# A linear-attention and FFN layer on eight cores: another order of the first four tiles

## The edit

The beginning is put in another order. TensorE multiplies zeros (23 matmuls into the state bank) around the first two turnings of x. Values and FFN go slice by slice over all four tiles, tile 0's keys follow, and the first betas come behind them. Squares and head sums of two tiles are interleaved. The clip of tiles 0 to 3 goes from VectorE to GpSimd. x of tiles 2 and 3 waits for slices of Wv, x of tile 4 and the beta row for the first slice of Wk, tile 5's x comes behind the third turning of keys, and the bias row goes to GpSimd's queue ahead of Wk. At tile 4, half of its values precedes the scores of tile 0, and half of its FFN the context.

```diff
 def pe_program(pe):
+        pe.wait_ge(zeros_done, 1)
+        busy(16)
         pe.wait_ge(ident_done, 1)
         turn_x(0)
+        busy(4)
         turn_x(1)
-        slices("v", Wv, (0, 1), value_slice)
-        for t in range(2, LEAD):
-            xnT_ready(t)
-            project("v", Wv, t, 0)
-            project("v", Wv, t, 1)
-        slices("y", Wf, (0, 1), ffn_slice)
+        busy(3)
+        slices("v", Wv, (0, 1), 0, 4, value_slice)
+        turn_x(2)
+        slices("v", Wv, (0, 1), 4, 6, value_slice)
+        turn_x(3)
+        slices("v", Wv, (2,), 0, 6, value_slice)
+        slices("v", Wv, (3,), 0, 6, value_slice)
+        slices("v", Wv, (0, 1, 2, 3), 6, 8, value_slice)
+        slices("y", Wf, (0, 1), 0, 3, ffn_slice)
+        slices("y", Wf, (2, 3), 0, 3, ffn_slice)
+        slices("y", Wf, (0, 1, 2, 3), 3, 8, ffn_slice)
+        slices("k", Wk, (0,), 0, 8, key_slice)
         first_betas()
-        for t in range(2, LEAD):
-            project("y", Wf, t, 0)
-            project("y", Wf, t, 1)
-        slices("k", Wk, (0,), key_slice)
...
+        project("v", Wv, t, 0)
         scores(0)
-        project("v", Wv, t, 0)
         project("v", Wv, t, 1)
+        project("y", Wf, t, 0)
         context(0)
-        project("y", Wf, t, 0)
         project("y", Wf, t, 1)
 def act_program(act):
-        rstd_of(LEAD)
-        normalise(LEAD)
+        n = 0
+        square(("k", 0, 0), n)
+        square(("k", 0, 1), n + 1)
         beta_of(0, 0, LEAD * H)
+        for t in range(LEAD):
+            if t + 1 < LEAD:
+                square(("k", t + 1, 0), n + 2)
+            rk_of(t)
+            if t + 1 < LEAD:
+                square(("k", t + 1, 1), n + 3)
+            n += 2
+            if t == 1:
+                rstd_of(LEAD)
+                normalise(LEAD)
...
 def dve_program(v):
+        v.memset(sT[:, 0:512], 0.0).then_inc(zeros_done, 1)
...
+        for t in range(LEAD):
+            n += 2
+            guard(ssk, t, n, guard_k)
+            if t + 1 < LEAD:
+                head_sums(ssk, t + 1, n, 0)
+            key_factor(t)
+            keys(t)
+            if t + 1 < LEAD:
+                head_sums(ssk, t + 1, n + 1, 1)
+            if t == 0:
+                stats(LEAD)
+            if t == 1:
+                shift(LEAD)
...
 def pool_program(pool):
+        pool.dma_start(bias[:, :], fbi_hbm.broadcast_to([128, D])).then_inc(bias_landed, 16)
         for W, hbm, landed in ((Wk, wk_hbm, wk_landed), (Wq, wq_hbm, wq_landed)):
...
+        for t in range(LEAD):
+            pool.wait_ge(frees["y_ev"], 2 * t + 2)
+            pool.tensor_scalar(slot(outt, t, OS), slot(outt, t, OS), CLIP, -CLIP,
+                               ALU.min, ALU.max).then_inc(first_clipped, 1)
 def sp_program(sp):
-        for t in range(LEAD):
-            load(t)
+        load(0)
+        load(1)
+        sp.wait_ge(wv_landed[0], 16)
+        load(2)
+        sp.wait_ge(wv_landed[1], 16)
+        load(3)
+        sp.wait_ge(wk_landed[0], 16)
         sp.dma_start(bb[:, :], bb_hbm.broadcast_to([128, H])).then_inc(bb_landed, 16)
-        sp.wait_ge(wv_landed[NT - 1], 16)
         load(LEAD)
-        sp.dma_start(bias[:, :], fbi_hbm.broadcast_to([128, D])).then_inc(bias_landed, 16)
-        load(LEAD + 1)
-        turn_x(LEAD)
-        for t in range(LEAD):
-            turn_k(t)
+        turn_k(0)
+        turn_k(1)
+        turn_x(LEAD)
+        turn_k(2)
+        load(LEAD + 1)
+        turn_k(3)
         turn_q(0)
...
```

More of the change, by code:

```diff
@@ L75, in bank_tables @@
         first("v", "v_ev", t)
-    for t in range(2):
+    for t in range(LEAD):
         first("y", "y_ev", t)
+    first("k", "kh_done", 0)
     add(("b", 0), 7, "z_done", 1)
-    for t in range(2, LEAD):
-        first("y", "y_ev", t)
-    for t in range(LEAD):
+    for t in range(1, LEAD):
         first("k", "kh_done", t)
@@ L98, in bank_tables @@
             pair("q", "qh_done", t)
+            turn(("v", t, 0), "v_ev", 2 * t + 1)
             score(0)
-            pair("v", "v_ev", t)
+            turn(("v", t, 1), "v_ev", 2 * t + 2)
+            turn(("y", t, 0), "y_ev", 2 * t + 1)
             context(0)
-            pair("y", "y_ev", t)
+            turn(("y", t, 1), "y_ev", 2 * t + 2)
             pair("w", "w_add", 0)
@@ L237, in build_program @@
     clipped = new_sem("clipped")
+    first_clipped = new_sem("first_clipped")
+    zeros_done = new_sem("zeros_done")
     x_in = new_sem("x_in")
@@ L285, in turn_x, with slices @@
             ins.then_inc(bank_full, 1)
[L287 to L291, removed]
+        def slices(kind, W, tiles, d0, d1, there):
+            for di in range(d0, d1):
+                there(di)
                 for t in tiles:
@@ L303, in slices, with busy @@
                             ins.then_inc(bank_full, 1)
+        def busy(n):
+            for _ in range(n):
+                pe.matmul(pS[:, :], sT[:, 0:128], sT[:, 0:512], start=True, stop=True)
         def value_slice(di):
-            if di >= 4 and di - 2 < LEAD:
-                turn_x(di - 2)
             pe.wait_ge(wv_landed[di], 16)
@@ L423, in pe_program @@
             project("k", Wk, t, 1)
-        slices("q", Wq, (0,), query_slice)
+        slices("q", Wq, (0,), 0, 8, query_slice)
         for t in range(1, LEAD):
@@ L559, in act_program @@
         rstd_of(0)
+        xnT_evac(0)
         rstd_of(1)
-        xnT_evac(0)
         xnT_evac(1)
         rstd_of(2)
+        xnT_evac(2)
         rstd_of(3)
-        xnT_evac(2)
         xnT_evac(3)
@@ L569, in act_program @@
             v_evac(t, 1)
-        rstd_of(LEAD)
-        normalise(LEAD)
+        n = 0
+        square(("k", 0, 0), n)
+        square(("k", 0, 1), n + 1)
         beta_of(0, 0, LEAD * H)
+        for t in range(LEAD):
[8 more added lines that the diff above has]
+                normalise(LEAD)
+        square(("q", 0, 0), n)
+        square(("q", 0, 1), n + 1)
+        for t in range(LEAD):
+            if t + 1 < LEAD:
+                square(("q", t + 1, 0), n + 2)
+            rq_of(t)
+            if t + 1 < LEAD:
+                square(("q", t + 1, 1), n + 3)
+            n += 2
         rstd_of(LEAD + 1)
         normalise(LEAD + 1)
-        n = 0
-        for t in range(LEAD):
[L577 to L585, removed]
         t = LEAD
@@ L753, in mix @@
                 if j == 0:
-                    v.wait_ge(clipped, t + 1)
+                    if t < LEAD:
+                        v.wait_ge(first_clipped, t + 1)
+                    else:
+                        v.wait_ge(clipped, t - LEAD + 1)
                     if t == LAST:
@@ L771, in dve_program @@
         stats(0)
+        first_affine(0)
         stats(1)
-        first_affine(0)
         first_affine(1)
         stats(2)
+        first_affine(2)
         stats(3)
-        first_affine(2)
         first_affine(3)
@@ L783, in dve_program @@
             sign(i)
-        stats(LEAD)
-        shift(LEAD)
         v.wait_ge(bias_landed, 16)
-        for t in range(2):
+        for t in range(LEAD):
             ffn(t, 0)
             ffn(t, 1)
+        n = 0
+        head_sums(ssk, 0, n, 0)
         first_logits()
-        clip(0)
-        clip(1)
+        head_sums(ssk, 0, n + 1, 1)
+        for t in range(LEAD):
+            n += 2
+            guard(ssk, t, n, guard_k)
+            if t + 1 < LEAD:
+                head_sums(ssk, t + 1, n, 0)
+            key_factor(t)
+            keys(t)
+            if t + 1 < LEAD:
+                head_sums(ssk, t + 1, n + 1, 1)
[3 more added lines that the diff above has]
+                shift(LEAD)
+        head_sums(ssq, 0, n, 0)
+        head_sums(ssq, 0, n + 1, 1)
+        for t in range(LEAD):
+            n += 2
+            guard(ssq, t, n, guard_q)
+            if t + 1 < LEAD:
+                head_sums(ssq, t + 1, n, 0)
+            queries(t)
+            if t + 1 < LEAD:
+                head_sums(ssq, t + 1, n + 1, 1)
         stats(LEAD + 1)
         shift(LEAD + 1)
[L795 to L812, removed]
         t = LEAD
@@ L885, in dve_program @@
         clip(LAST)
-        v.wait_ge(clipped, LAST + 1)
+        v.wait_ge(clipped, LAST - LEAD + 1)
         v.tensor_tensor(slot(outt, LAST, OS), slot(outt, LAST, OS), slot(xf, LAST, XS), ALU.add).then_inc(x_in, 1)
@@ L945, in store @@
             sp.dma_start(out_hbm[t * TL:(t + 1) * TL, :], slot(outt, t, OS)).then_inc(stored[t % OS], 16)
-        for t in range(LEAD):
-            load(t)
+        load(0)
[5 more added lines that the diff above has]
+        sp.wait_ge(wk_landed[0], 16)
         sp.dma_start(bb[:, :], bb_hbm.broadcast_to([128, H])).then_inc(bb_landed, 16)
-        sp.wait_ge(wv_landed[NT - 1], 16)
         load(LEAD)
-        sp.dma_start(bias[:, :], fbi_hbm.broadcast_to([128, D])).then_inc(bias_landed, 16)
+        turn_k(0)
+        turn_k(1)
+        turn_x(LEAD)
+        turn_k(2)
         load(LEAD + 1)
-        turn_x(LEAD)
-        for t in range(LEAD):
-            turn_k(t)
+        turn_k(3)
```

(5 more changed lines are left out.)

## The program it belongs to

```python
xn  = layernorm(x)                                    # (16, 2048, 1024)
q, k, v = xn @ Wq, xn @ Wk, xn @ Wv                   # 16 heads of 64
beta = sigmoid(xn @ Wb + bb)
q, k = l2norm(q), l2norm(k)
scores = tril((q @ k.T) * beta)                       # no softmax
att = (scores @ v) @ Wo
ffn = clip(xn @ sign(weights).T * scale + bias, -100, 100)
out = x + att + ffn
```

## Baseline

| | before |
|---|---|
| median of 3 runs | 666.2 us (665.46 to 667.06) |
| the profiled execution | 667.18 us, span of its slowest core 665.5 us |
| spans of the cores | 660.0 to 665.5 us |
| TensorE busy in the span | 636.4 us (96%) |
| VectorE, ScalarE, GpSimd busy | 437.4, 272.0, 52.3 us |

### One profiled run, no edit

One profiled execution on the slowest core, in us unless ns is written; L12 is line 12 of the kernel. 1 busy time (PEld: TensorE's weight loads), 2 busy tenths in 40 slices (PEclk: granted clock), 3 DMA queues, 4 the chain that ended last, 5 costly groups with the idle time before them and its releaser, 6 DMA issues.

```text
span 665.5 us, 14353 instructions; the slowest of 8 cores (660.0 to 665.5 us)
## 1 busy us (share of the span) xinstructions
PE 636.4 (96%) x4832; PEld 311.6 (47%) x4832; DVE 437.4 (66%) x820; ACT 272.0 (41%) x629; POOL 52.3 (8%) x79
## 2 busy tenths in 40 slices
PE   2969979999999999999999999999999999999997
PEld 1424434555555454555544445554545555454553
DVE  6167777667666766666677666667666666766565
ACT  3303333543444344444443444444444443444440
POOL 6050020001010000000000000000000000000000
PEclk9969998999999999999999999999999999999999
DMA  7999798486575555555655665556545665655534
GB/s 166 209 294 170 114 154 202 89 191 97 128 180 116 128 109 118 130 128 129 118 126 122 104 128 135 130 109 125 130 107 132 128 129 111 131 91 99 111 80 111
DMA packets 117382, 88.26 MB, mean 133 GB/s; under 512 B 99648, under 2 KB 99648, under 8 KB 117312
## 3 DMA queue, kind: packets, MB, share of 16 engines
q1 hardware_dynamic: 106800, 58.22, 37.7%
q0 software_dynamic: 10512, 29.14, 25.1%
HBM read 55.12 MB, written 16.78 MB: 108 GB/s over the span
## 4 chain that ended last, share of the span: by engine, by line
PE 82%; DMA 8%; DVE 4%; ACT 2%; POOL 2%; issue 2%; ACTq 0%; DVEq 0%; SPq 0%; POOLq 0%
PE pB L340 57%; PE pB L352 16%; DMA outt<-wfT 4%; DMA Wk<-wk 3%; PE pB L367 3%; PE pB L387 3%; PE pB L394 2%; PE pS L403 1%; DVE ssq L685 1%; DVE ssk L685 1%; DVE qh L698 1%; PE pB L332 1%; POOL Wv L895 1%; POOL Wk L905 1%; ACT sq L520 1%
## 5 line engine op out<-in xcount | busy, mean ns | idle before, releaser
L352 PE MATMUL pB<-Wo,ctxT 128*128 128x512 bf16 x512 | 115.7, 379 | 1.1 <-ACT ctxT L542 0.9
L340 PE MATMUL pB<-Wq,xnT 128*128 128x512 bf16 x488 | 114.7, 380 | 0.0
L340 PE MATMUL pB<-Wk,xnT 128*128 128x512 bf16 x488 | 110.3, 380 | 0.0
L340 PE MATMUL pB<-Wv,xnT 128*128 128x512 bf16 x472 | 109.0, 385 | 0.0
L340 PE MATMUL pB<-Wf,xnT 128*128 128x512 bf16 x472 | 106.7, 379 | 0.0
L520 ACT ACTIVATE sq<-pB 128x512 f32<-128x512 f32 x126 | 74.6, 597 | 60.1 <-PE pB L340 55.9
L731 DVE TENSOR_TENSOR sT<-pB,mask 128x512 bf16<-128x512 f32 x128 | 79.1, 679 | 0.8 <-PE pB L367 0.4
L352 PEld LDWEIGHTS pB<-Wo,ctxT 128*128 128x128 bf16 x512 | 49.8, 98 | 61.1 <-issue 1.6
L685 DVE TENSOR_REDUCE ssq<-sq 128x8 f32<-128x512 f32 x64 | 43.3, 684 | 46.7 <-ACT sq L520 46.7
L340 PEld LDWEIGHTS pB<-Wv,xnT 128*128 128x128 bf16 x472 | 46.7, 99 | 57.5 <-issue 3.4
L340 PEld LDWEIGHTS pB<-Wf,xnT 128*128 128x128 bf16 x472 | 45.7, 98 | 54.5
(11 more groups left out here) (84 smaller groups left out, 532.7 us busy)
## 6 DMA issues: line engine op xcount, KB each, us to landing
xf<-x SPq DMA_DIRECT2D x32, 512.0 KB, 4.4
outt<-x POOLq DMA_DIRECT2D x31, 512.0 KB, 6.0
out<-outt SPq DMA_DIRECT2D x31, 512.0 KB, 2.8
outt<-wfT POOLq DMA_DIRECT2D x8, 512.0 KB, 26.2
Wv<-wv POOLq DMA_DIRECT2D x8, 256.0 KB, 15.7
Wk<-wk POOLq DMA_DIRECT2D x8, 256.0 KB, 17.6
Wq<-wq POOLq DMA_DIRECT2D x8, 256.0 KB, 26.6
Wo<-wo POOLq DMA_DIRECT2D x8, 256.0 KB, 10.1
```

The costliest lines, as they stand in the source:

```text
L340: ins = pe.matmul(b, slot(xnT, t, XTS, di * 128, di * 128 + 128), W[:, di * D + j * 512:di * D + j * 512 + 512], start=(di == 0), stop=(di ...
L352: ins = pe.matmul(b, slot(ctxT, t, CS, p * 128, p * 128 + 128), Wo[:, p * D + j * 512:p * D + j * 512 + 512], start=(p == 0), stop=(p == P ...
```

## On the chip

Change in run time: +0.76%.

The changed kernel took 671.65 us (median of 4 runs, 669.89 to 673.02), the kernel before 666.63 us in the same comparison: ratio 1.0076, 95% interval 1.0048 to 1.0105. It is slower by 0.8%; the prediction was 660.2 us.

A forecast was written before the change was run, and what follows sets the result against it. It took the kernel, where the change acts, to be bound first by weight transfers, then by TensorE. Wk 3.5, betas -2, clock -2.5, gap 5 and squares 2 summed to a 6 us gain: 660.2 us, range 654.5 to 665.2.

The forecast's parts named there:

- The gap in front of tile 4's values: TensorE's 3.4 us wait for the eviction of tile 4's keys plus about 2.6 us of low clock; 5 of 6 us regained.
- squares would no longer hold tile 4's keys: At tile 4's keys: squares no longer delay them, a gain of 2 us.
- Wk earlier by 3.5 us: Ahead of Wk, tile 5's load and tile 4's turning leave the transfers; Wk's last slice lands about 3.5 us earlier.
- Betas and clock: Around Wk: first betas (32 small matmuls) cost about 2 us, leaving the low clock of idle TensorE about 2.5 us more.
- the zeros ahead of x: At the start, where TensorE is ahead of the weights: they hardly reach the end; no size given.
- The side of "slower": Wk no earlier (bias row shares its queue), betas and clock cost 4.5 us, tile 4's keys still last: 669 us; slower 0.07.
- the sum's largest term: At tile 4's gap: interleaved squares, clip off VectorE and half of tile 4's values regain 5 of 6 us.

The follow-up runs named there:

- the x of tiles 4 to 7 in time: Changed kernel with x of tiles 4 and 5 handled as before, loads of tiles 6 and 7 behind the third turning of keys: 668.7 us beside 667.7, ratio 1.0011.

## Afterwards

### Why the prediction was wrong

**The main cause.** The change moved the preparation of tile 5 (statistics on VectorE, normalising on ScalarE; the lines with `stats(LEAD + 1)`, `shift(LEAD + 1)`, `rstd_of(LEAD + 1)` and `normalise(LEAD + 1)`, which the shortened diff leaves out) from ahead of the keys to the place right in front of tile 4's squares, and its turning behind all queries. Both engines take their work in program order: ScalarE stood idle for 2.99 us until tile 5's statistics came, while tile 4's keys lay finished in their banks. The Trainium skill states this order in "PSUM — Partial Sum Buffer", section "Engine vs sequencer instructions": the queues of ScalarE, VectorE and GpSimd are strictly first in, first out; this trace agrees, with tile 4's squares starting at 95.3 us behind a normalising of 1.24 us for a tile that TensorE wanted at 114 us. So tile 4's keys were evicted 7.9 us after the last queries of the first four tiles, not 4.25 us, and TensorE, with nothing else to do, waited for them on every core. Over eight kernels that stretch takes two values: 7.9 us on every core of the four in which tile 5 stands there, 4.25 us on every core of the four in which it does not. That move alone, made in the kernel before, raised the wait of TensorE from 3.4 to 7.0 us and the time by 0.45% (interval 0.30 to 0.60), of the 0.76% that the whole change cost. With the x of tiles 4 and 5 put back in the changed kernel, and the loads of tiles 6 and 7 moved ahead, the ratio came from 1.0076 to 1.0011 (0.9996 to 1.0026).

**The step that failed.** The gap in front of tile 4's values had cost 6 us. The prediction took 5 us of them back, by the interleaved squares, by the clip that left VectorE and by half of tile 4's values as filling, and 2 us more because squares would no longer hold tile 4's keys: -7 us in all. Measured was +4.1 us in the stretch from tile 4's betas to the first output mix, which holds the same work (mean of the cores, 21.66 to 25.73 us). The prediction took the kernel to be bound by TensorE behind the weights, and the gap's length to be given by what TensorE had left. It is given by a chain on VectorE and ScalarE that ends at its own time: in the kernel before, the chain of waits has no matmul from 62.95 us until tile 4's first keys are evicted at 97.91 us. With the values half moved ahead, TensorE only waited at two places, 5.5 and 2.3 us, and with the split undone, 6.3 to 6.6 us at one. The interleaving did not end that chain earlier either: the last queries ahead of tile 4 were evicted at 90.0 us in both kernels, in the mean of the cores. And the prediction read from the diff only what left VectorE, not the four lines that put tile 5 in front of tile 4. Without those lines the forecast would still have been too large: with tile 5 prepared early again, the same stretch was 19.4 and 20.5 us in two kernels, 2.3 and 1.2 us less than before, not 7.

**What was not seen at all.** In the SyncE queue the turning of tile 5 went in front of the load of tile 6, which already stood behind the four turnings of queries. The load was issued at 104.4 us and landed at 112.0 us, and VectorE, whose next instruction wanted it, left the banks of the FFN and of the mix standing. From tile 0's output mix to the next context this cost 0.9 us in the mean of the cores and 3.9 us on the slowest. With the loads of tiles 6 and 7 earlier, and nothing else changed, that stretch was 9.6 or 9.7 us on all cores, and the ratio came from 1.0076 to 1.0047, though the intervals of the two overlap.

**Wk earlier by 3.5 us.** The forecast was read off the slowest core, and from slowest core to slowest core Wk's last slice did land 4.5 us earlier. In the mean of the eight cores it was 2.0 us (59.3 to 57.3 us). Five of the eight cores of the kernel before did not wait for Wk at that place, so in the mean the second keys began only 0.8 us earlier, betas included. One core's wait is not the kernel's.

**Betas and clock.** The first betas behind Wk took 0.9 us (put at 2). Ahead of Wk TensorE was busy for 1.6 of 5 us, and in the two slices of 5 us behind that the clock was 0.57 and 0.75, so in part at the level of 1.2 GHz and in part at that of 2.4 GHz. The 40 matmuls of the next keys took 10.2 us on that core, for 8.8 in the kernel before; in the mean of the cores this stretch lost 1.3 us (put at 2.5). Direction right, sizes too large. That the zeros ahead of x did nothing for the end fits with the traces, but was not tried by itself.

**The side of "slower".** The prediction's way to a slower kernel was Wk no earlier, betas and clock paid at 4.5 us, and tile 4's keys still last, 669 us, at 0.07; 4.5 us on 666.2 would have been 670.7. Its last part happened, tile 4's keys still came last, for a reason that it did not name, and Wk did land earlier. Where the sum's largest term rests on one wait becoming shorter, all instructions ahead of its releaser should have been listed first.

**What stays open.** With the x of tiles 4 to 7 in time (668.7 us beside 667.7), the stretch from tile 4's betas to the first output mix is 20.5 us, 1.2 us less than before, but the second keys start 2.7 us later. In the mean Wk's last slice lands at 60.8 us there, 1.5 us later than before the change, and ahead of the first keys TensorE waits 1.8 to 4.1 us for the FFN's evictions, which now stand behind tile 5's statistics. A place for tile 5 that costs nothing was not found, and whether the new start could then gain was not tried.

### What to carry to other kernels

When a diff reorders an in-order engine, write down, for the wait that ends last, everything that now stands between its releaser and the release, work for other tiles too. Work placed ahead in program order is only free if its own inputs and its time fit before the critical tile's are there. And if TensorE waits on a chain of other engines, moving its own work to the other side of the wait changes where it waits and hardly until when.

### What the runs showed of the hardware

The issue of a transposing DMA (128x1024 bf16) on SyncE took 1.23 us in the median of the 32 turnings of queries on the slowest core of the kernel after. The last two of the first four took 2.6 and 10.4 us, while the eight slices of Wo, issued from 85.8 us on, were landing until 104.1 us; in the kernel before, the last took 7.4 us. What holds the issue is not shown. Loads of x stand behind these turnings in the same queue, and were issued at 104.4 and at 100.5 us; issuing such a load took 0.4 to 0.5 us, behind them and, for tile 5, between earlier turnings. The clip of 128x1024 f32 took 1.04 us on GpSimd and 0.69 us on VectorE.
